# The residual addition behind the attention norm, moved from VectorE to GpSimd

### What is the reference?

```python
x = L0_attn_hidden                                   # (8, 1024, 128) float32
x = x + _layernorm(_L0_attn_ref(_layernorm(x), ...)) # <- this addition
x = x + _layernorm(_L0_ffn_ref(_layernorm(x), ...))

# _L0_attn_ref: rmsnorm, in_proj, causal conv, chunked SSD scan, gate by silu(z), rmsnorm, out_proj, + residual
# _L0_ffn_ref: softmax over 8 experts, top 2, relu(x @ W1 + b1) @ W2 + b2, weighted sum
```

### What was edited?

The addition of x leaves `dve_post2` and becomes `pool_post2`, on GpSimd, with the same wait and the same semaphore to signal. In the loop it stands behind the scatters of a group's first tile and ahead of `pool_gate`. For the last two groups it stands in step 0 of `pool_tail`, one ahead of the scatters of group 12 (GROUPS - 4), one ahead of those of group 13.

```diff
@@ dve_post2
         for i in range(TG):
             DVE.tensor_scalar(ob[:, i, :], ob[:, i, :], pmv[:, i, 0:1], pt[:, 3, i:i + 1], ALU.subtract, ALU.mult
                               ).then_inc(centred.sem, 1)
+
+    def pool_post2(pl, g):
+
         x = xall[:, g * TG:(g + 1) * TG, 0:D]
-        dve.wait_ge(centred.sem, centred.of(g))
-        DVE.tensor_tensor(x, ob[:], x, ALU.add).then_inc(x2_ready.sem, 1)
+        pl.wait_ge(centred.sem, centred.of(g))
+        PL.tensor_tensor(x, ob[:], x, ALU.add).then_inc(x2_ready.sem, 1)
@@ pool_body
             pool_route_norm(pl, q)
         for q, n in plan("scatter", g, i):
             pool_scatter(pl, q, n, 1)
+        if i == 0 and g >= 2:
+            pool_post2(pl, g - 2)
         pool_gate(pl, t, i, g, par, tp)
@@ pool_tail
         if step == 0:
+            pool_post2(pl, G_LAST - 1)
             pool_scatter_group(pl, GROUPS - 4)
+            pool_post2(pl, G_LAST)
             pool_scatter_group(pl, GROUPS - 3)
             pool_route_norm(pl, G_LAST - 1)
```

### Where does the old version spend its time?

How to read it: one execution, slowest core, us unless ns; L and a number is a source line. 1 busy time by engine, 2 the same in 40 slices (tenths; PEclk the granted TensorE clock), 3 DMA queues, 4 the chain that set the end, 5 groups by cost and what they waited for, 6 DMA issues and landing times.

```text
span 1032.2 us, 24562 instructions
## 1 busy us (share of the span) xinstructions
PE 807.2 (78%) x7544; PEld 673.1 (65%) x7544; DVE 759.0 (74%) x2293; ACT 687.5 (67%) x1596; POOL 576.0 (56%) x832
## 2 busy tenths in 40 slices
PE   3699999999999999999999998556455766767600
PEld 2578788777777777777777777446445766666500
DVE  4567889899899999899999898744343444447576
ACT  4578888788788778778778775344344555557544
POOL 4244445466576575666666666566655565555522
PEclk9699999999999999999999999758668888889855
DMA  6000000000000000000000004312224222264434
GB/s 191 11 2 4 4 3 4 9 18 17 17 18 14 20 15 18 21 15 17 20 12 20 17 16 127 90 59 69 64 60 114 75 81 74 59 195 122 117 100 145
DMA packets 64817, 53.04 MB, mean 51 GB/s; under 512 B 11127, under 2 KB 58515, under 8 KB 64688
## 3 DMA queue, kind: packets, MB, share of 16 engines
q1 hardware_dynamic: 55600, 34.40, 12.3%
q0 software_dynamic: 9088, 17.07, 5.2%
HBM read 26.70 MB, written 25.50 MB: 51 GB/s over the span
## 4 chain that ended last, share of the span: by engine, by line
PE 49%; DVE 16%; issue 11%; ACT 8%; another core or an unknown queue 6%; DMA 3%; SPq 3%; DVEq 1%; POOL 1%; POOLq 0%; ACTq 0%
PE bank L859 6%; PE bank L656 5%; PE bank L658 4%; PE bank L657 4%; PE bank L2000 3%; PE bank L931 3%; PE bank L843 3%; PE bank L920 3%; PE bank L914 2%; PE bank L845 2%; PE bank L877 2%; PE bank L870 2%; ACT moe_hid L1986 2%; DMA rows<-csplit 2%
## 5 line engine op out<-in xcount | busy, mean ns | idle before, releaser
L2025 POOL DMA_INDIRECT expert_results<-moe_y,moe_dest x156 | 156.5, 1003 | 105.7 <-issue 53.7
L1305 POOL DMA_INDIRECT expert_rows<-xall,row_index x128 | 135.9, 1061 | 39.5 <-issue 26.5
L2000 PE MATMUL bank<-moe_w,moe_hid 128*128 x624 | 105.9, 324 | 42.9 <-ACT moe_hid L1986 36.0
L1020 POOL TENSOR_TENSOR y<-y,zt 128x256 f32<-128x256 f32 x64 | 46.7, 730 | 155.3 <-issue 112.4
L2000 PEld LDWEIGHTS bank<-moe_w,moe_hid 128*128 128x128 f32 x624 | 96.0, 234 | 47.2 <-issue 46.3
L943 ACT ACTIVATE m<-bank 128x512 f32<-128x512 f32 x128 | 69.2, 592 | 69.3 <-PE bank L845 69.1
L656 PE MATMUL bank<-thi,whi 128*128 128x512 f32 x224 | 106.0, 473 | 10.3 <-ACT bt L697 4.5
L2018 DVE TENSOR_TENSOR moe_y<-bank,moe_b 128x256 f32<-128x256 f32 x78 | 32.9, 422 | 101.1 <-remote 66.7
L1986 ACT ACTIVATE moe_hid<-bank,moe_b_now 128x256 f32<-128x256 f32 x156 | 64.9, 468 | 53.2 <-remote 38.0
L1029 DVE TENSOR_TENSOR mg<-bank,m 128x512 f32<-128x512 f32 x128 | 82.3, 685 | 16.2 <-PE bank L859 15.0
L658 PE MATMUL bank<-thi,wlo 128*128 128x512 f32 x224 | 90.4, 404 | 0.0
(11 more groups left out here) (235 smaller groups left out, 2467.2 us busy)
## 6 DMA issues: line engine op xcount, KB each, us to landing
moe_block_in<-expert_rows SPq DMA_DIRECT2D x78, 132.0 KB
rows<-expert_results SPq DMA_DIRECT2D x12, 512.0 KB
out_dram<-m SPq DMA_DIRECT2D x16, 256.0 KB
expert_results<-moe_y,moe_dest POOLq DMA_INDIRECT x156
expert_rows<-spare_row SPq DMA_DIRECT2D x18, 132.0 KB
parts<-csplit SPq DMA_DIRECT2D x128, 4.0 KB
rows<-csplit SPq DMA_DIRECT2D x128, 4.0 KB
expert_rows<-xall,row_index POOLq DMA_INDIRECT x128
```

Source lines behind the costliest of these rows:

```text
L1305: PL.indirect_dma_start(buckets[n], bass.IndirectOffsetOnAxis(row_index[:, k, t:t + 1], 0), xall[:, t, :], None).then_inc(scattered[n], 16)
L2000: mm = PE.matmul(down_at(b)[:, col(i)], hid[:, b % 2, n, col(i)], w2[:, bass.ds(e, 1), n, :].rearrange("p o d -> p (o d)"), start=n == 0, ...
L2025: PL.indirect_dma_start(back_d, bass.IndirectOffsetOnAxis(dest[:, b % BACK, n:n + 1], 0), yout[:, b % BACK, n, :], None, bounds_check=2 * ...
```

### How fast was the old version?

| | |
|---|---|
| median of 3 runs | 1034.17 us (1031.57 to 1034.45) |
| profiled execution | 1034.0 us, span 1032.2 us |
| PE busy | 807.2 us (78%) |
| DVE busy | 759.0 us (74%) |
| ACT busy | 687.5 us (67%) |
| POOL busy | 576.0 us (56%) |
| 385 to 640 us: PE / DVE / ACT / POOL busy | 239.66 / 234.84 / 197.85 / 161.58 us of 255 |
| 680 to 770 us: the same | 46.49 / 34.92 / 31.79 / 53.23 us of 90 |
| 770 to 1000 us: the same | 145.46 / 123.00 / 131.26 / 128.02 us of 230 |

### What did the forecast say?

In the attention part TensorE was taken to set the pace, with VectorE close beside it. The loop's -8 us and +3 us behind it sum to -5 us: 1029.2 us, range 1021 to 1038.

### What happened to the run time?

| | before | after |
|---|---|---|
| median of 8 runs | 1031.88 us (1028.63 to 1034.45) | 1051.26 us (1047.73 to 1053.10) |
| profiled execution, span | 1034.0 us, 1032.2 us | 1051.84 us, 1050.0 us |
| VectorE (DVE) busy | 759.0 us | 767.2 us |
| GpSimd (POOL) busy | 576.0 us | 590.2 us |
| first to last gate of the loop | 55.5 to 668.3: 612.8 us | 50.5 to 672.1: 621.6 us |

The account below looks back on a forecast made before the run.

Parts of the forecast that it names:

- The change takes 0.7 to 1.2 us a group from VectorE: Attention loop, start of a group: moving the addition to GpSimd frees VectorE of 0.7 to 1.2 us.
- The loop term, -8 us: Attention loop: VectorE reaches the dt product earlier, saving 0.6 of TensorE's 0.8 us idle time for 13 groups: -8 us.
- GpSimd's wait for y swallows the addition: Attention loop, ahead of GpSimd's gate: its 2.40 us wait for y takes in the addition, estimated at 1.44 us.
- The returns start near 710 us: Behind the attention part: GpSimd's first returns of expert rows start near 710 us, not at 697.7, behind eight scatters.
- GpSimd's idle time and eight return buffers absorb most of that: Behind the attention part: idle 5.75 and 3.6 us absorb most of 12 us, buffers hide the late start; +3 us left.
- VectorE's wait for a returned buffer: Behind the attention part: VectorE's 3.56 us wait at 746 grows by the 2 us or so left of the delay.
- The way to the slower side that the prediction named: Behind the attention part: VectorE's buffer waits delay the last group's routing; whole 12 us on top of -8, 1038 us; slower 0.18.

### Why was the prediction wrong?

It forecast 1029.2 us, 5 us below the 1034.17 us known then; the kernel takes 1051.26 us, 1.82% more than the kernel before, which took 1031.88 us beside it.

**The main cause.** There are two, and they add. In the attention loop GpSimd's addition, 1.28 us, holds up VectorE for as long as it runs, ahead of the dt product for which TensorE waits once a group: VectorE's next product took 1.96 us for 0.51. Behind the loop GpSimd now waits 7.6 and 5.4 us for VectorE with scatters behind both waits that were ready, and the work of that stretch comes later as GpSimd comes later. With GpSimd's addition in the loop alone the kernel was 1.13% slower, with it behind the loop alone 0.77%.

**"The change takes 0.7 to 1.2 us a group from VectorE": this step failed.** The addition left, but the two routing products that stand next on VectorE, 32 columns each, grew by more than that: the first from a median of 0.51 us to 1.96, the second from 0.19 to 0.62. The trace before had shown the sign, and the prediction quoted it as a mere difference in duration: VectorE's addition took 1.20 us where GpSimd worked beside it and 0.69 us where it did not, and GpSimd's product next to it took 1.15 us for 0.74. With GpSimd's operation cut from 512 to 4 columns, in the same place and with the same waits, the first product took 0.20 us and the kernel 1023.46 us, against 1041.6 us with all columns and 1031.11 us before. The Trainium skill, "SBUF — State Buffer", section "Who interferes with whom", states that a VectorE instruction with two SBUF inputs contends with a GpSimd instruction that reads SBUF, that one with at most one SBUF input (outside certain modes) does not, and that the order of issue decides who is blocked. On the first two the trace agrees: both of the products that grew read two SBUF tiles, and VectorE's reduction of one tile, which in nine groups of the kernel before ran wholly beside a product of GpSimd (from 396.86 to 398.01 us in this one), kept its 0.17 us there:

```profile
397.35 0.17 DVE L1248 TENSOR_REDUCE mtop<-logits 128x4 f32<-128x32 f32 x1
```

On the order the recorded starts do not agree; see the last section.

**The loop term, -8 us: the sign was wrong with that step.** The loop became 8.8 us longer, of which 7.0 us lie ahead of its last group (6.9 with the loop's part alone); in groups 3 to 13 it is 0.52 us a group. That TensorE's wait for VectorE's dt product is what moves was right, but it moved the other way, from 8.1 to 14.3 us. That relief of VectorE would bring 0.6 us a group was about right too, had there been any: with 4 columns a group was 0.78 us shorter than before and that wait fell to 0.4 us.

**"GpSimd's wait for y swallows the addition": this held.** The addition took 1.28 us, where 1.44 had been estimated, and GpSimd still waits 2.18 us ahead of its gate, for 2.40 before. The gate is not late on GpSimd's account. But the price of an operation on GpSimd was looked for on GpSimd, and it fell due on VectorE.

**"The returns start near 710 us": the number held, at 710.4 us, in part by luck.** The addition for the last group with eight scatters behind it does put 12.4 us between the addition's start and the first return. But counted from the last gate the returns are 9.0 us later than before (38.4 us for 29.4), not 12; the other 3.8 us are the loop, which ended later, where the forecast had it end 8 us earlier.

**"GpSimd's idle time and eight return buffers absorb most of that": this step failed.** It gave 3 us to the tail; the tail cost 9.1 us up to VectorE's sum for block 11 of the experts. The idle times in question, 3.62 and 5.75 us, are waits of GpSimd for VectorE's row indices. The first did absorb 3.3 us: 0.30 was left of it. The second grew to 9.35 us, for the last group's indices came late themselves: 72.4 us behind the last gate instead of 63.4. VectorE makes them between the experts' blocks, and its waits ahead of the sums for these blocks had grown, up to block 11 from 32.1 to 40.3 us. From the last gate to the sum of block 11 GpSimd was busy 56.0 us and idle 36.3 us before, busy 57.3 and idle 44.0 after: of the 9.1 us lost, 7.7 are idle time. A kernel that delays GpSimd by 13.6 us at this place, with both additions on VectorE, took 1.06% longer; one with both additions behind the loop on GpSimd, but the scatters ahead of them, took the time of the kernel before (ratio 1.0011).

**VectorE's wait for a returned buffer: this failed as well.** The forecast let the 3.56 us that VectorE waits at 746 us grow. In the changed kernel no wait of VectorE is for a returned buffer. The way to the slower side that the prediction named came true in its effect, as the routing of the last group was pushed back and nearly all of the delay was paid, but not by the waits for buffers that it gave as the reason, and not on top of a gain in the loop.

**A reason of mine that fell afterwards.** The profile after shows VectorE idle for 4.75 us until GpSimd has made the coefficients of group 14, behind the scatters of group 13. With the addition moved behind the loop alone and the coefficients ahead of those scatters that wait was gone, and the time was the same (1.0092 of the kernel before, for 1.0077 with the wait). A wait that is removed shortens nothing where another ends later; here the returns of GpSimd started no earlier.

**What stays open.** Why the stretch follows GpSimd so closely is not settled; see the last section.

### What carries over to other kernels?

Before an elementwise operation with two SBUF inputs goes from VectorE to GpSimd, look at what VectorE will do in the same microsecond: if that has two SBUF inputs too, as the routing products here, it can be held as long as GpSimd's operation runs (1.96 us for 0.51), and the move frees nothing; one form with two durations, with and without GpSimd at work (1.20 and 0.69 us), was the sign of it in the trace before. On an engine that runs in order, a wait costs what stands behind it: put the work that is ready ahead of the work that has to wait. Idle time later on is a reserve only if its end does not depend on the work that comes late: of the two stretches here, 3.62 us were used up and 5.75 us became 9.35.

### What did the runs show of the hardware?

Waits for TensorE end late while GpSimd issues indirect DMAs back to back. In the kernel before TensorE's products for block 12 are recorded as done at 735.3 us (the first line, TensorE's timeline), yet ScalarE's wait for them ends at 752.74 us (the second line, its timeline), within a run of 20 indirect DMAs of GpSimd from 732.1 to 757.4 us (what ended the wait the profile gives as "remote", no engine's record):

```profile
734.99 0.28 PE L1979 MATMUL bank<-moe_t_hi,moe_w_now 128*128 128x256 f32 x1
```

```profile
752.74 0.84 ACT L1986 ACTIVATE moe_hid<-bank,moe_b_now 128x256 f32<-128x256 f32 x2 [10.89 <-remote]
```

VectorE's sum for block 11, which also waits for TensorE, started 3.0 to 3.4 us behind the end of this run in all eight kernels, wherever the run lay: before it ended at 757.4 and the sum started at 760.5; in the changed kernel it ended at 770.2:

```profile
773.35 0.42 DVE L2025 TENSOR_TENSOR moe_y<-bank,moe_b 128x256 f32<-128x256 f32 x1 [11.54 <-remote]
```

ScalarE's wait for block 12 keeps no such distance: it ended between 5.5 us ahead of the end of the run and 3.3 us behind it. Waits of VectorE that end with GpSimd's run of DMAs would explain why most of GpSimd's lateness is paid here, but this is a coincidence in time that eight traces share. What ends these waits so late was not tried, and is open.

An indirect DMA of GpSimd did not hold VectorE's operations with two SBUF inputs. In the kernel before, the addition for the last group started at 697.63 us, 0.10 us ahead of such a DMA of 1.51 us, and took 0.69 us; the product of 32 columns two operations behind it ran wholly beside that DMA and took 0.19 us:

```profile
698.45 0.19 DVE L1250 TENSOR_TENSOR hit<-logits,mtop 128x32 f32<-128x32 f32 x1
```

The last is small. With 512 columns VectorE's held product is recorded as starting about 0.54 us ahead of GpSimd's addition (394.63 and 395.17 us), while GpSimd's DMA ahead of it still runs, and lasts until the addition's end; with 4 columns, from the same place beside the same DMA, it is through in 0.20 us. A product of 0.19 us should have been done before the addition began. In the kernel before it is the same: VectorE's addition starts at 396.23 us, 0.63 us ahead of GpSimd's product, and takes 1.20 us. The Trainium skill, "Perfetto Trace Analysis", section "GPSIMD Engine Instruction", says that a GpSimd instruction's span in a profile is unreliable; that would fit, and no run here tells it from another reason.
